# Attention edge stage of a four-layer GNN: scaling the gathered rows on ScalarE and VectorE

**Profiler page.** How to read it: one execution, slowest core, us unless ns; L and a number is a source line. 1 busy time by engine, 2 the same in 40 slices (tenths; PEclk the granted TensorE clock), 3 DMA queues, 4 the chain that set the end, 5 groups by cost and what they waited for, 6 DMA issues and landing times. The chain is left out here.

```text
span 7283.0 us, 111461 instructions
## 1 busy us (share of the span) xinstructions
PE 5200.7 (71%) x26060; PEld 3869.0 (53%) x26060; DVE 4755.8 (65%) x13555; ACT 2623.2 (36%) x5500; POOL 3863.6 (53%) x3845
## 2 busy tenths in 40 slices
PE   3654888899999998886667667777466367466466
PEld 2443666566666665554445444444456356356455
DVE  5985777566666665333899978887279336246269
ACT  3552556333333333443222255555122123123122
POOL 0003666333333332776555467676775577676776
PEclk8886878899999999998888888888577568578578
DMA  4544666443434443343444466665478369479379
GB/s 161 173 159 85 198 198 204 148 138 128 137 130 136 132 134 106 121 122 108 129 148 148 152 198 204 204 205 180 132 222 243 102 180 282 125 197 286 109 203 262
DMA packets 1206407, 1206.93 MB, mean 166 GB/s; under 512 B 227819, under 2 KB 910595, under 8 KB 1205984
## 3 DMA queue, kind: packets, MB, share of 16 engines
q1 hardware_dynamic: 846624, 493.13, 24.2%
q0 software_dynamic: 144512, 337.01, 17.3%
q10 hardware_dynamic: 215040, 374.17, 13.7%
HBM read 647.14 MB, written 559.12 MB: 166 GB/s over the span
## 5 line engine op out<-in xcount | busy, mean ns | idle before, releaser
L1901 PE MATMUL p_acc<-p_ring,p_hot 128*128 x6272 | 1278.2, 375 | 873.2 <-ACT p_hot L1887 794.3
L1901 PEld LDWEIGHTS p_acc<-p_ring,p_hot 128*128 128x128 f32 x6272 | 1150.8, 263 | 1001.3 <-issue 991.0
L1871 POOL DMA_INDIRECT p_ring<-z_tab,r_src_i x1176 | 1124.9, 957 | 518.1 <-issue 336.9
L1887 ACT CAST p_hot<-m_s 128x512 f32<-128x512 uint8 x784 | 481.3, 618 | 1676.4 <-POOLq L1877 1459.9
L1213 PE MATMUL n_py<-r_w_agg,n_aggt 128*128 128x384 f32 x3136 | 1076.6, 487 | 1.1 <-DVE n_x L1268 1.1
L1213 PEld LDWEIGHTS n_py<-r_w_agg,n_aggt 128*128 128x128 f32 x3136 | 566.9, 191 | 311.9 <-ACT n_aggt L1298 1.3
L1157 POOL TENSOR_TENSOR n_xc<-n_x,r_c_post 128x512 f32<-128x512 f32 x98 | 125.2, 1277 | 894.5 <-DVE n_x L1256 894.4
L425 ACT ACTIVATE n_h<-n_x,n_ln_shift,n_ln_scale 128x128 f32<-128x128 f32 x1176 | 484.0, 481 | 221.2 <-DVE n_ln_shift L418 221.2
L447 POOL DMA_INDIRECT e_rows<-m_tab,r_src_i x392 | 370.3, 945 | 356.2 <-DVE e_scaled L1554 235.1
L447 POOL DMA_INDIRECT e_rows<-b_tab,r_src_i x392 | 425.7, 1086 | 248.7 <-issue 133.7
L1359 POOL DMA_INDIRECT dn_tab<-m_dlog,r_first_i x392 | 413.7, 1055 | 178.0 <-issue 119.3
(11 more groups left out here) (307 smaller groups left out, 11239.0 us busy)
## 6 DMA issues: line engine op xcount, KB each, us to landing
e_tab<-e_res ACTq DMA_DIRECT2D x98, 1024.0 KB
e_tab<-e_res ACTq DMA_DIRECT2D x98, 776.0 KB
z_tab<-p_z SPq DMA_DIRECT2D x294, 256.0 KB
h_tab<-n_h ACTq DMA_DIRECT2D x196, 256.0 KB, 3.6
n_h<-h_tab SPq DMA_DIRECT2D x196, 256.0 KB
y_tab<-p_total SPq DMA_DIRECT2D x196, 256.0 KB
p_y<-y_tab SPq DMA_DIRECT2D x196, 256.0 KB
n_x<-in_x SPq DMA_DIRECT2D x194, 256.0 KB
```

Source lines behind the costliest of these rows:

```text
L1871: pool.indirect_dma_start(out=self.ring[:, slot * D:(slot + 1) * D], out_offset=None, in_=self.table[:, :], in_offset=bass.IndirectOffsetO ...
L1887: act.copy(self.hot[:, t % TPG, :], s8[:, t, :]).then_inc(self.hot_there, 1)
L1901: ins = pe.matmul(self.acc[:, bass.ds(node * D, D)], self.hot[:, t % TPG, k * P:(k + 1) * P], self.ring[:, bass.ds(at[s] * D, D)], start=F ...
```

**Timings so far.**

| | before |
|---|---|
| median of 3 runs, us | 7280.06 (7270.86 to 7281.01) |
| profiled execution, own time, us | 7284.73 |
| span of its profile, us | 7283.0 |
| busy, whole span: TensorE / VectorE / ScalarE / GpSimd | 71% / 65% / 36% / 53% |
| 3820 to 4000 us, within the stage: TensorE / VectorE / ScalarE / GpSimd busy, us of 180 | 128.44 / 170.57 / 44.11 / 92.95 |
| DMA share, granted TensorE clock in that stretch | 0.49, 0.88 |

**Computes.**

```python
a1 = jnp.exp(jax.nn.relu(e @ W_att_1 + b_att_1))        # e = [h[src], h[dst]]; a2, a3 alike
att1 = jax.ops.segment_sum(a1, dst, num_segments=N)     # att2, att3 alike
avg_a = (a1 / att1[dst] + a2 / att2[dst] + a3 / att3[dst]) / 3.0
m = avg_a * relu(relu(relu(hs @ W_msg_1 + b_msg_1) @ W_msg_2 + b_msg_2) @ W_msg_3 + b_msg_3)
h_neigh = jax.ops.segment_sum(m, dst, num_segments=N) / jnp.maximum(deg, 1.0)
```

**Change tried.** VectorE multiplies the four tiles by the first weight in one instruction. ScalarE, directly after the exponentials, multiplies them by the second and third weight, in eight copies with a scale per row. A new semaphore, scaled_too, tells TensorE and GpSimd when ScalarE is done.

```diff
 # gpsimd: before gathering into a buffer
-                    unrolled(gather_steps(pool, m1_tab, rows, src_i, got, sent,
-                                                lambda p, g: freed(p, scaled_there, g)))
+                    def used(p, g):
+                        freed(p, scaled_there, g)
+                        p.sem_inc(sent, 1)
+                        freed(p, scaled_too, g)
+
+                    unrolled(gather_steps(pool, m1_tab, rows, src_i, got, sent, used))
 # vector: scale_rows
                         ready(v, weights, g)
-                        for j in range(4):
-                            freed(v, turned[j], g)
-                        for k in range(TPG):
-                            ins = v.tensor_tensor(scaled[:, u, k], rows[:, u, k, 0:D].unsqueeze(1).to_broadcast([P, 3, D]),
-                                                  bc(weight[:, u, k, :], D), ALU.mult)
-                        ins.then_inc(scaled_there, 1)
+                        freed(v, turned[0], g)
+                        v.tensor_tensor(scaled[:, u, :, 0, :], rows[:, u, :, 0:D], bc(weight[:, u, :, 0], D), ALU.mult)\
+                            .then_inc(scaled_there, 1)
 # scalar: exps
                         freed(act, turned[3], g)
+                        freed(act, scaled_too, g)
                         act.activation(weight[:, u], logit[:, u], ACT.Exp).then_inc(weights, 1)
+                        ready(act, weights, g)
+                        for j in (1, 2):
+                            freed(act, turned[j], g)
+                            for k in range(TPG):
+                                ins = act.activation(scaled[:, u, k, j, :], rows[:, u, k, 0:D], ACT.Copy,
+                                                     scale=weight[:, u, k, j:j + 1])
+                        ins.then_inc(scaled_too, 1)
 # tensor: turn_in
                         for j in range(3):
+                            if j == 1:
+                                ready(pe, scaled_too, g)
                             pe.wait_ge(scanned[j], g + 1)
```

More of the change, by code:

```diff
@@ L1519, in build @@
             got, d_in, res_out = S.pair("got"), S.pair("d_in"), S.pair("res_out")
-            (sent, logits, logits2, weights, scaled_there, cleared, held) = (
-                S.sem(n) for n in ("sent", "logits", "logits2", "weights", "scaled_there", "cleared", "held"))
+            (sent, logits, logits2, weights, scaled_there, scaled_too, cleared, held) = (
+                S.sem(n) for n in ("sent", "logits", "logits2", "weights", "scaled_there", "scaled_too", "cleared", "held"))
             turned = [S.sem(f"turned{j}") for j in range(4)]
```

**Outcome.** Faster: a run takes 1.4% less time than it did.

The changed kernel takes 7181.34 us (median of 4 runs, 7171.72 to 7186.24) against 7280.53 us: a ratio of 0.9858, 95% interval 0.9832 to 0.9883, some 99 us less. The profiled execution has a span of 7184.5 us (its own time 7186.24), against 7283.0.

A forecast was written before the change was run, and what follows sets the result against it. VectorE was taken to set the pace in the attention's edge stage. Saving 126 us over 98 groups, less 10 us for delayed copies and semaphores, gave about 115 us off: 7165 us, between 7135 and 7220.

The forecast's parts named there:

- VectorE bounds the stage and a group would come down to about 5.9 us: Attention's edge stage: VectorE fills each 7.2 us group; swapping four products for one takes off 1.28 us, leaving about 5.9.
- eight products on ScalarE would take 2.1 to 3.2 us and fit into its waiting: Edge stage, each group: eight 128x128 scaled copies cost ScalarE 2.1 to 3.2 us, within its 5.5 us of waiting.
- the delayed copies would use up the slack: Edge stage: ScalarE's later copies out of PSUM, plus semaphores, cost 0.1 us per group, some 10 us.
- ScalarE, TensorE and VectorE would take turns and lose the gain: Edge stage: delayed copies and store collide with two result buffers; 1.7 us waiting per group, near 7320 us; slower: chance 0.06.
- 126 us less 10: Edge stage: 1.28 us saved in each of 98 groups, less the allowance for delayed copies and semaphores: about 115 us.

**Why the time came out as it did.**

The main cause: in this stage VectorE sets the pace, and 1.27 us of products left it in each group (1.88 us from product to scans before, 0.61 after). With ScalarE's products left out, groups take 6.02 us instead of 7.25, 119 us over the stage; ScalarE's doing the work costs 15 of these, so 104 us remain in the stage and 99 in the program.

That VectorE bounds the stage and a group would come down to about 5.9 us: right. VectorE's busy share of two stretches was 341.45 of 360 us before and is 330.65 after, and undisturbed groups take 5.93 to 6.09 us. It was the work and not the form: VectorE alone with three wide products gave 0.9989.

That eight products on ScalarE would take 2.1 to 3.2 us and fit into its waiting: right. From the first product to the first copy it is 2.35 us (3800.26 to 3802.61), and where no store is issued between them (the kernel with the products behind the copies) eight take 2.46 us, 0.30 us each from start to start. The Trainium skill, page "ScalarE: Activation LUTs", section "Rules for kernel authors", budgets about 0.3 us per instruction with a bias vector and 0.83 ns per element; that makes an estimate of 0.41 us for 128 elements. With a scale vector and no bias, one takes 388 ns in the trace, close to that; but they overlap, and it is the 0.30 us from start to start that prices eight. The same section says to multiply on VectorE rather than on ScalarE. VectorE is indeed the faster one here, 1.27 us for the two weights against 2.46, but ScalarE's time was free and VectorE's was not: adding the eight products to the kernel before changed nothing (1.0002).

That the delayed copies would use up the slack, at 0.1 us per group, some 10 us: the mechanism was right and the size was off. The price was 15 us in the stage (598.5 against 583.5), of which the waits of the scans for turned tiles name 9.7 us (a further 1.65 us of such waiting came after the last logits, while the stage emptied) and longer waits for gathered rows about 2 us. The forecast had it as an even loss; most of it falls on a quarter of the groups, 27 of 97, which take 0.15 to 1 us longer than the middle one (6.09 us). What sets nearly all of them apart is TensorE's clock (four have a wait for gathered rows only), as in this pair of groups; its timeline in the kernel after:

```profile
3840.66 2.67 PE L1626 MATMUL e_pr<-r_ident,e_run 128*128 128x128 f32 x12 [2.22 <-ACT e_res L1594]
...
3843.78 1.76 PE L435 MATMUL e_pt<-r_ident,e_scaled 128*128 128x128 f32 x12
...
3846.60 1.68 PE L1626 MATMUL e_pr<-r_ident,e_run 128*128 128x128 f32 x12 [0.62 <-ACT e_res L1594]
...
3848.54 1.53 PE L435 MATMUL e_pt<-r_ident,e_scaled 128*128 128x128 f32 x12
```

VectorE's timeline in the two groups:

```profile
3844.90 3.62 DVE L1567 TENSOR_TENSOR_SCAN e_run<-r_keep,e_run,e_pt 128x512 f32<-128x512 f32 x3 [0.58 <-PE e_pt L435]
...
3851.00 3.62 DVE L1567 TENSOR_TENSOR_SCAN e_run<-r_keep,e_run,e_pt 128x512 f32<-128x512 f32 x3
```

And the two stretches, with the granted clock third from the end:

```profile
3838.00:3844.00 6.00, 3.78 (x22) 3.12 (x20) 5.69 (x8) 4.22 (x15) 3.63 (x5) 0.74 0.58 175
3844.00:3850.00 6.00, 5.38 (x45) 4.62 (x45) 5.34 (x7) 3.57 (x12) 3.85 (x5) 0.98 0.64 184
```

Twelve transposes that turn sums back take 2.67 us in the stretch with a granted clock of 0.74, part of it at 1.2 GHz, and 1.68 us at 0.98, near the full 2.4 GHz. TensorE had stood still 2.22 us before the slow ones, waiting for ScalarE's copies. In the slow group VectorE's scans start 0.58 us late, in the next one at once. The copies are about equally late in every full group of this kernel (the first starts 2.97 to 3.19 us after the logits), and in 27 groups TensorE waited 2 us or more for them and then turned back at full clock: no scan behind one of these waited. Late copies at full clock do no harm, then; and with groups of 7.2 us, late copies and a slow clock together do none either (no such waits with ScalarE's products added to the kernel before). A slow clock without late copies does none in the short groups: with ScalarE's products left out, 7 groups turned back in 2.5 to 2.8 us, and no scan behind them waited. It takes the shorter group, the late copies and the slow clock at once.

That ScalarE, TensorE and VectorE would take turns and lose the gain: this did not happen. The waits for the result buffers came to a few us (one wait of 5.3 us of ScalarE's copies for the store between 3470 and 4080 us), although the DMA share rose from 0.49 to 0.59.

The predicted 7165 us came from 126 us less 10; measured were 99. The stage itself kept 104 of them: the saving was 119 rather than 126 us, since groups came down by 1.23 us rather than 1.28, and the price 15 rather than 10. The remaining 5 us or so lie behind the stage: some 3 us while it empties its pipeline, the rest in the next stage, within its scatter.

**What to carry to other kernels.**

Where one engine is busy from end to end in a stage, price a move by what leaves that engine from start to start, not by how fast the other engine does the work: 2.46 us on an idle ScalarE bought 1.27 us of VectorE. Then follow what the receiving engine does next: its old work now comes later, and the shorter stage has less slack for it. Moving the new work behind the old one cured that wait here and lengthened another (rows freed later for the gathers), so both ends of a buffer have to be counted before the order is changed.

**What the runs showed of the hardware.**

TensorE's granted clock in the stage followed the order of work on ScalarE, although TensorE's work per group was the same: 0.91 with the products ahead of the copies, 0.98 to 0.99 with the products behind them or left out, 0.85 to 0.86 with them ahead in groups of 7.26 us. In the first and last case TensorE stands still for 2 to 3 us in some groups, waiting for the copies; with the products left out its waits around the turns are about 0.3 to 0.6 us. Long waits are not the whole cause, though: in the kernel before no wait of TensorE in the stage is longer than 0.83 us, and its clock was 0.88 to 0.90 in groups of 7.25 us. Nor does one wait decide it: in the kernel after, TensorE turned back at full clock behind 27 waits of 2 us or more. So the order of work on an engine with time to spare changed the clock of another one; what in that order does it is not shown.
